# State and outputs of a head in one product of 64 columns in a chunked gated-delta walk

**Profiler page.** How to read it: one execution, slowest core, us unless ns; L and a number is a source line. 1 busy time by engine, 2 the same in 40 slices (tenths; PEclk the granted TensorE clock), 3 DMA queues, 4 the chain that set the end, 5 groups by cost and what they waited for, 6 DMA issues and landing times.

```text
span 608.3 us, 17638 instructions
## 1 busy us (share of the span) xinstructions
PE 443.9 (73%) x7544; PEld 263.1 (43%) x7544; DVE 418.9 (69%) x823; ACT 293.9 (48%) x690; POOL 141.6 (23%) x249
## 2 busy tenths in 40 slices
PE   3768888798998999897429835628936677777855
PEld 2433343333333332342329822425535666675644
DVE  6786678788888989842413345679995997553498
ACT  2706576777787878856003305653314421232142
POOL 4013233213201121314523435107000710000020
PEclk9957899999999999978559986978968755855968
DMA  3566362162224210000137930000000000000002
GB/s 99 158 147 115 107 106 69 39 106 110 58 46 108 74 21 4 15 1 16 44 98 196 260 98 1 2 1 3 2 1 3 5 3 4 4 4 5 0 2 69
DMA packets 46835, 33.53 MB, mean 55 GB/s; under 512 B 9510, under 2 KB 44070, under 8 KB 46630
## 3 DMA queue, kind: packets, MB, share of 16 engines
q1 hardware_dynamic: 45734, 30.18, 19.9%
q0 software_dynamic: 1024, 2.23, 1.1%
HBM read 20.21 MB, written 11.80 MB: 53 GB/s over the span
## 4 chain that ended last, share of the span: by engine, by line
PE 44%; DVE 29%; ACT 11%; issue 7%; DMA 6%; POOL 2%; SPq 2%; ACTq 0%; DVEq 0%; POOLq 0%
PE ps L703 10%; DVE mx L895 6%; PE ps L684 6%; DVE mt L1871 5%; PE ps L646 4%; ACT PR L801 4%; DVE Mp L1873 4%; PE ps L1132 3%; DMA KS<-Dk 3%; PE ps L1157 2%; PE ps L1552 2%; DVE bst L255 2%; PE ps L1636 2%; PE ps L283 1%; ACT OT L815 1%
## 5 line engine op out<-in xcount | busy, mean ns | idle before, releaser
L895 DVE TENSOR_REDUCE mx<-ps 128x2 f32<-128x1024 f32 (+3 forms) x160 | 172.2, 1114 | 40.4 <-PE ps L652 28.0
L801 ACT ACTIVATE PR<-ps 128x512 f32<-128x512 f32 (+3 forms) x384 | 166.3, 491 | 59.5 <-PE ps L684 56.5
L703 PE MATMUL ps<-PR,VX 128*9 128x256 f32 (+4 forms) x1408 | 98.4, 353 | 8.3 <-ACT OT L815 4.5
L646 PE MATMUL ps<-KS,QS 48*128 48x512 bf16 (+3 forms) x384 | 65.0, 346 | 15.7 <-DVE mx L895 7.6
L684 PE MATMUL ps<-QS,KS 51*128 51x512 bf16 (+3 forms) x384 | 66.7, 343 | 9.9 <-ACT PR L801 7.3
L546 POOL TENSOR_SCALAR_AFFINE_SELECT PR<-PR 128x512 f32<-128x512 f32 x64 | 40.7, 636 | 107.5 <-ACT PR L801 107.4
L684 PEld LDWEIGHTS ps<-QS,KS 51*128 51x128 bf16 x384 | 18.8, 93 | 73.4 <-ACT PR L801 59.0
L703 PEld LDWEIGHTS ps<-PR,VX 128*9 128x9 f32 x1408 | 21.2, 89 | 44.2 <-issue 16.0
L283 PE MATMUL ps<-ident,XN 128*128 128x128 f32 x48 | 11.1, 381 | 34.4 <-ACT XN L1290 18.4
L652 PE MATMUL ps<-maskW,eyeW 64*128 64x128 bf16 (+1 forms) x512 | 33.0, 219 | 0.0
L652 PEld LDWEIGHTS ps<-maskW,eyeW 64*128 64x128 bf16 x512 | 26.2, 104 | 13.2 <-issue 2.9
(11 more groups left out here) (269 smaller groups left out, 863.3 us busy)
## 6 DMA issues: line engine op xcount, KB each, us to landing
W1s<-in_L_ffn_W_dram SPq DMA_DIRECT2D x16, 256.0 KB, 3.4
W2s<-in_L_ffn_W_dram SPq DMA_DIRECT2D x16, 256.0 KB, 4.3
QS<-Dq SPq DMA_DIRECT2D x6, 384.0 KB, 6.0
KS<-Dk SPq DMA_DIRECT2D x6, 384.0 KB, 9.1
Dq<-QP SPq DMA_DIRECT2D x4, 384.0 KB, 2.6
Dk<-KP SPq DMA_DIRECT2D x4, 384.0 KB, 3.3
BT<-places SPq DMA_DIRECT2D x4, 288.0 KB, 4.1
X<-in_L_attn_x_dram SPq DMA_DIRECT2D x4, 256.0 KB, 3.9
```

Of the source, the lines that this page charges most:

```text
L646: mm = nc.tensor.matmul(o[:, j, z * w:z * w + w], QS[rows, 2 * b + c, g, a, qi * P:qi * P + P], KS[rows, 2 * b + k0 // QH, g, a, 0:w], sta ...
L703: mm = nc.tensor.matmul(bank(PVB)[32 * e:32 * e + HD + 1, 512 - w + lo:512 - w + lo + n_q], VX[:, b * BPB + kb, 4 * g + e, :], PR[:, tile_ ...
L801: nc.scalar.activation(PR[:, k % SLOTS, e, 0:w], sbank(r)[:, 0:w], ACT.Exp).then_inc(a_sr, 1)
L895: nc.vector.tensor_reduce(o, x, AX.X, ALU.max, negate=True).then_inc(a_vr, 1)
```

**Old kernel.**

| | before |
|---|---|
| time, median of 3 runs | 610.22 us |
| profiled execution's own time | 610.08 us |
| its span | 608.3 us |
| PE busy | 443.9 us (73%) |
| DVE busy | 418.9 us (69%) |
| ACT busy | 293.9 us (48%) |
| POOL busy | 141.6 us (23%) |
| inversion of the second half on DVE (chain of waits) | 485.58 to 510.4 us |
| second walk (timeline of PE and ACT) | 528 to 558.5 us |
| mean granted clock of the whole execution | 0.832 |
| granted clock in 486 to 514 us, 520 to 528, 528 to 558.5, 558.5 to 576 | 0.50, 1.00, 0.53, 0.84 |

**Computes.**

```python
q, k = _l2norm(q), _l2norm(k)
def step(S, inp):
    qt, kt, vt, bt, gt = inp
    S = S * jnp.exp(gt)[..., None, None]
    u = bt[..., None] * (vt - jnp.einsum('bhk,bhkv->bhv', kt, S))
    S = S + jnp.einsum('bhk,bhv->bhkv', kt, u)
    ot = jnp.einsum('bhk,bhkv->bhv', qt, S)
    return (S, ot)
o = o * jax.lax.rsqrt(jnp.mean(o * o, axis=-1, keepdims=True) + EPS) * g_norm_w
o = o * (g * jax.nn.sigmoid(g))
y = o.reshape(b, l, VALUE_DIM) @ W_so
```

**Modification.** The weights of a product now hold the state part and the output part of a chunk side by side (`KA2` and `AG` get 96 columns: keys, attention, keys again), so that one product of 64 columns writes a head's new state and its outputs. Heads 0 and 1 share the output partitions 0 to 63 and heads 2 and 3 the partitions 64 to 127, each pair in two PSUM banks. One ACT copy of 96 columns per step takes states and outputs into `SO`. The outputs of the first half go from there to `Os` by eight DMAs, those of the second half by small DVE copies. The write strengths (sigmoid of `W_b`) are multiplied into key rows `KB` on POOL, turned on DVE and used as weights of the Gram products, instead of being multiplied into the decay matrix and the right sides. The norm weights are multiplied into the output weights `WS` once, instead of into the gates on POOL.

```diff
...
+        def chunk_outputs(b, h, c0, c1, e0):
+            q = h ^ 1
+            return (Os[band(h), b * HC + c0:b * HC + c1, 0:DV],
+                    SO[band(q), b, e0:e0 + c1 - c0, h % 2 * DV:(h % 2 + 1) * DV])
+        def c_sync(sp):
+            sp.wait_ge(c_clr, 1)
+            for b in range(B):
+                sp.wait_ge(c_s[b], HC)
+                for h in range(GH):
+                    sp.dma_start(*chunk_outputs(b, h, 0, HC, 1)).then_inc(c_oe, 16)
...
+        KB = Mp[:, :, :]
+        KA2 = sb("KA2", [P, 2, NH, 96], F32, cctx)
         base2 = sb("base2", [P, NH, 64], F32, cctx)
-        AG = sb("AG", [P, 2, NH, 64], F32, cctx)
-        Wd = sb("Wd", [P, 2, NH, RW], F32, cctx)
+        AG = sb("AG", [P, NH, 96], F32, cctx)
+        Wd = sb("Wd", [P, NH, RW], F32, cctx)
         G0 = sb("G0", [P, NH, DV], F32, cctx)
         GT = (G0[:, :, :], PJ[:, :, 2 * DK + DV:2 * DK + 2 * DV])
-        Sx = sb("Sx", [P, B, NC + 1, DV], F32, cctx)
+        SO = sb("SO", [P, B, HC + 1, 2 * DV], F32, cctx)
...
+                pool.wait_ge(c_kn, hf + 1)
+                nc.gpsimd.tensor_tensor(KB, KN[:, :, :], rowwise(sm[:, hf, 8, :], 32), ALU.mult).then_inc(c_kb, 1)
+                pool.wait_ge(c_pje, NG * (hf + 1))
+                if hf:
+                    pool.wait_ge(c_w, NR)
+                nc.gpsimd.tensor_copy(R[:, :, 0:DV], PJ[:, :, 2 * DK:2 * DK + DV]).then_inc(c_r, 1)
+                pool.wait_ge(c_kbt, hf + 1)
...
+                nc.gpsimd.tensor_tensor(R[:, :, DV:DV + DK], KN[:, :, 0:DK], rowwise(sm[:, hf, 5, :], DK),
+                                        ALU.mult).then_inc(c_r, 1)
                 pool.wait_ge(c_be, hf + 1)
-                pool.wait_ge(c_pje, NG * (hf + 1))
-                if hf:
-                    pool.wait_ge(c_w, NR)
-                nc.gpsimd.tensor_tensor(R[:, :, 0:DV], PJ[:, :, 2 * DK:2 * DK + DV], rowwise(sm[:, hf, 8, :], DV),
-                                        ALU.mult).then_inc(c_r, 1)
-                nc.gpsimd.tensor_tensor(R[:, :, DV:DV + DK], KN[:, :, 0:DK], rowwise(sm[:, hf, 9, :], DK),
-                                        ALU.mult).then_inc(c_r, 1)
-                nc.gpsimd.tensor_tensor(KA2[:, hf, :, 0:DK], KN[:, :, 0:DK], rowwise(sm[:, hf, 6, :], DK), ALU.mult
-                                        ).then_inc(c_kd, 1)
+                for at in (0, 64):
+                    nc.gpsimd.tensor_tensor(KA2[:, hf, :, at:at + DK], KN[:, :, 0:DK], rowwise(sm[:, hf, 9, :], DK),
+                                            ALU.mult).then_inc(c_kd, 1)
...
-                pool.wait_ge(c_gg, hf + 1)
-                nc.gpsimd.tensor_tensor(GT[hf], PJ[:, :, 2 * DK + DV:2 * DK + 2 * DV],
-                                        gn[:, :].unsqueeze(1).to_broadcast([P, NH, DV]), ALU.mult).then_inc(c_gw, 1)
...
-            for k in range(HC):
-                outputs(pe, k)
...
-                                          KQ[band(h), n, 0:32], KQ[band(h), n, :], start=True, stop=True)
+                                          KT2[band(h), n, :], KQ[band(h), n, :], start=True, stop=True)
...
-        def state_bank(k, b):
...
+        def state_banks(k, b):
+            i = 2 + 2 * b if k > HC and k % 2 else 6 * b
+            return ps[:, i:i + 2, 0:DV]
+        def entry(k):
+            return k if k <= HC else k - HC - 1
+        def step_part(k, b, lhs, rhs, start):
+            n = b * HC + k % HC
+            for s in range(2):
+                for h in (s, 2 + s):
+                    mm = nc.tensor.matmul(state_banks(k, b)[64 * (h // 2):64 * (h // 2) + 64, s, :],
+                                          lhs(h, n, slice(32 * s, 32 * s + 64)), rhs(h, n, s), start=start, stop=not start)
+            return mm
+        def from_chunk(k, b):
+            return step_part(k, b, lambda h, n, w: KA2[band(h), k // HC, n, w],
+                             lambda h, n, s: Wd[band(h), n, 0:DV], True)
+        def from_state(k, b):
+            return step_part(k, b, lambda h, n, w: AG[band(h), n, w],
+                             lambda h, n, s: SO[band(h), b, entry(k), s * DV:(s + 1) * DV], False)
 
         def state_steps(pe, hf):
             if hf == 0:
                 pe.wait_ge(c_zs, 4)
                 pe.wait_ge(c_gs, 2)
-            for b in range(B):
-                state_adds(pe, hf * HC, b)
             for c in range(HC):
                 k = hf * HC + c
                 for b in range(B):
-                    n = b * HC + c
-                    pe.wait_ge(c_age, 4 * hf + n // 8 + 1)
+                    if c % 4 == 0:
+                        pe.wait_ge(c_age, 4 * hf + c // 4 + 1)
                     if k:
                         pe.wait_ge(c_s[b], k)
-                    for h in range(GH):
-                        mm = nc.tensor.matmul(state_bank(k, b)[band(h), 0:DV], AG[band(h), hf, n, 0:32],
-                                              Sx[band(h), b, k, :], start=False, stop=True)
-                    mm.then_inc(c_sp[b], 1)
-                    if c + 1 < HC:
-                        state_adds(pe, k + 1, b)
-                if hf:
-                    outputs(pe, k)
-        def outputs(pe, k):
...
+                    if hf == 0 or c == 0:
+                        from_chunk(k, b)
+                    from_state(k, b).then_inc(c_sp[b], 1)
+                    if hf and c + 1 < HC:
+                        if c == 0:
+                            pe.wait_ge(c_age, 8)
+                        from_chunk(k + 1, b)
...
-            for g in range(2):
-                copy_outputs(act, 0, g)
...
         def copy_states(act, k):
             for b in range(B):
                 act.wait_ge(c_sp[b], k + 1)
-                nc.scalar.activation(Sx[:, b, k + 1, :], state_bank(k, b)[:, 0:DV], ACT.Copy).then_inc(c_s[b], 1)
-        def copy_outputs(act, hf, g):
...
+                if k == HC:
+                    act.wait_ge(c_oe, 16 * B * GH)
+                nc.scalar.activation(SO[:, b, entry(k + 1), :].rearrange("p (s v) -> p s v", s=2), state_banks(k, b),
+                                     ACT.Copy).then_inc(c_s[b], 1)
...
+            for j in range(2):
+                nc.vector.tensor_scalar(WS[:, j, :], WS[:, j, :], gnc[:, j:j + 1], None, ALU.mult).then_inc(c_so, 1)
...
+            dve.wait_ge(c_ot, 1)
+            take_outputs(dve, v, 0, 8)
             scaled_outputs(dve, v, 1, 0, 8)
+            take_outputs(dve, v, 8, HC - 2)
+            take_outputs(dve, v, HC - 2, HC)
...
-            nc.vector.tensor_tensor(KN[:, :, 0:DK], PJ[:, :, DK:2 * DK], rowwise(rs[:, :, 1], DK), ALU.mult)
+            nc.vector.tensor_tensor(KN[:, :, 0:DK], PJ[:, :, DK:2 * DK], rowwise(rs[:, :, 1], DK), ALU.mult
+                                    ).then_inc(c_kn, 1)
+            dve.wait_ge(c_kn, hf + 1)
             v.fence(nc.vector.tensor_tensor(QN[:, :, 0:DK], PJ[:, :, 0:DK], rowwise(rs[:, :, 0], DK), ALU.mult))
             nc.vector.transpose(KQ[:, :, 0:32], KN[:, :, :]).then_inc(c_n, 1)
             nc.vector.transpose(KQ[:, :, 32:64], QN[:, :, :]).then_inc(c_kq, 1)
+            dve.wait_ge(c_kb, hf + 1)
+            if hf:
+                dve.wait_ge(c_w, NR)
+            nc.vector.transpose(KT2[:, :, :], KB).then_inc(c_kbt, 1)
...
-            v.fence(nc.vector.tensor_tensor(Ed[:, :, :], rowwise(gsum[:, 0, :], 32), Et[:, :, :], ALU.subtract))
+            v.fence(nc.vector.tensor_tensor(Ed[:, :, :], Et[:, :, :], rowwise(gsum[:, 0, :], 32), ALU.subtract))
...
-            nc.vector.tensor_tensor(s(9), s(8), s(5), ALU.mult).then_inc(c_be, 1)
+            nc.vector.tensor_tensor(s(9), s(8), s(6), ALU.mult).then_inc(c_be, 1)
             dve.wait_ge(c_ed, hf + 1)
-            v.fence(nc.vector.transpose(Et[:, :, :], Ed[:, :, :]))
-            v.fence(nc.vector.tensor_tensor(Ed[:, :, :], Ed[:, :, :], rowwise(s(8), 32), ALU.mult))
...
-                nc.vector.tensor_tensor(KA2[:, hf, n, 32:64], gram[:, n, 32:64], Et[:, n, :], ALU.mult
+                nc.vector.tensor_tensor(KA2[:, hf, n, 32:64], gram[:, n, 32:64], Ed[:, n, :], ALU.mult
...
-                v.fence(nc.vector.tensor_tensor(m, Lp[:, r0, r0 + 1:CH].unsqueeze(2).to_broadcast([P, r, w]),
+                v.fence(nc.vector.tensor_tensor(m, Lp[:, r0 + 1:CH, r0].unsqueeze(2).to_broadcast([P, r, w]),
...
-                n = slice(8 * g, 8 * g + 8)
-                nc.vector.tensor_tensor(AG[:, hf, n, :], base2[:, n, :],
-                                        bank(2 + g).rearrange("p (n c) -> p n c", c=64), ALU.subtract).then_inc(c_age, 1)
+                to, fro = quarter(AG[:, :, :], g), quarter(base2[:, :, :], g)
+                x = bank(2 + g).rearrange("p (b c w) -> p b c w", b=B, w=64)
+                nc.vector.tensor_tensor(to[:, :, :, 0:64], fro, x, ALU.subtract)
+                nc.vector.tensor_tensor(to[:, :, :, 64:96], fro[:, :, :, 0:32], x[:, :, :, 0:32], ALU.subtract
+                                        ).then_inc(c_age, 1)
+        def take_outputs(dve, v, c0, c1):
```

(99 more changed lines are left out.)

**Effect.** The kernel now needs 2.9% less time.

| | before | after |
|---|---|---|
| time, median of 4 runs each | 610.01 us | 593.17 us (590.44 to 593.86) |
| ratio, with its 95% interval | | 0.9708 (0.9668 to 0.9748) |
| span of the profiled execution | 608.3 us | 592.0 us |
| normed keys of the first half to last transpose of the second inversion (start to start, DVE) | 406.34 to 511.93: 105.6 us | 406.91 to 506.92: 100.0 us |
| from there to the end of the layer's last addition | to 578.45: 66.5 us | to 562.22: 55.3 us |

The two stretches give 5.6 and 11.2 us; the normed keys began 0.6 us later, so 16.2 of the 16.3 us between the spans are accounted for. Both are used for every kernel, because the part ahead of this layer moved by up to 5 us between executions of like code.

The account below looks back on a forecast made before the run. The prediction took the second walk to bound the stretch from the second solve until the outputs are normed. It summed 610.2 - 9 (tail) - 3 (before and in the inversions) to 598.5 us, range 592 to 606.

Parts of the forecast that it names:

- a second walk at the cost of states alone: Second walk, after the second solve: instruction count of states alone, sixteen steps about 18.5 us instead of 30.5, 12 us less.
- the stretch before it: Before each inversion and in its first operation: net 1 to 2 us less for each half, 3 us in the sum.
- The rival in the forecast: Second walk: heads sharing columns don't run together, walk stays 30 us, other work adds about 3: 613 us; chance slower 0.05.
- DVE would take over: Second walk's end: DVE's own program ends some 8 us after the shorter walk would let it start the last part.
- the tail at 8 to 9 us: From the second walk to the end: 9 to 10 us gained, less 1.
- The last norm: DVE after the second walk: start put at 552 to 553 instead of 559.51.
- the 24 DVE copies: Second walk: DVE copies the outputs in 24 small operations, about 6 us.
- The wait for the last square root: Tail: the 3.38 us wait for ACT nearly goes, because the first half's mixing no longer stands before the square root.
- the 1 us charged: Tail: 1 us taken off the gain for four more subtractions and a lower clock in the last mixing.
- the held operation: Inversion's first operation: 3.13 us for 31 elements, seemingly held back by POOL's multiplication, which goes.
- fear of the new key product: Before each inversion: POOL's new key product can hold back DVE's query product in the same way; no size given.
- The first walk and its outputs give nothing: First walk: it and its outputs lie beside the inversion, so shortening them gains nothing.

**Why the prediction was right, and what it had wrong.**

**Main cause: TensorE's instruction count in the second walk.** The forecast was 598.5 us (592 to 606), mostly from a second walk at the cost of states alone. Measured were 593.17 us. The tail, from the last transpose of the second inversion to the layer's last addition, fell from 66.5 to 55.3 us, and with each 64-column product split in two again, all else left changed, it was 65.6 and the kernel took 600.9 us; split in the first walk alone, 56.3 and 593.75. The walk halved its products from 32 to 16 a step. Each product stands in the trace as two matmuls and two weight loads (1,024 matmul records fewer for 512 output products), so a step went from 128 instructions to 64. The forecast's mechanism held. Its time was 5.3 us too high and the range held by 1.2 us, since the two terms below, the tail and the stretch before it, were both put too low. The rival in the forecast, that two heads sharing columns would not run at once, fell: a step takes 0.85 us, and the array's busy time went from 20.89 to 14.54 us.

**What the products cost is not array time alone.** With the split products the array is busy 14.33 us, as with the whole ones, but the walk takes 28.5 us instead of 21.2. It stops for 1.6 to 2.4 us after every 256 instructions, with nothing to wait for that the profile shows, and the instruction queue moves 8 blocks in the walk instead of 4. The kernel before had such holes too (0.7 to 1.6 us), and its walk was as long (28.6 us) with the array busy 20.89 us: where the array needed less, the holes grew. In all three kernels TensorE went on after a hole every 3.5 to 4.2 us. So the two long walks were set by their number of blocks of 256 instructions, and not by the array; after the change the fewer blocks and DVE's 4.28 us, told below, fill the walk. That loading the blocks makes the holes is the reading that fits, and was not tried by itself. The Trainium skill, "Runtime: NRT & Kernel Launch", section "Instruction fetch mechanics", says that the instruction memory is refilled in blocks of 256 instructions; the trace agrees with the spacing. The same section calls the fetch mostly hidden; these walks of tiny products disagree, with holes of 0.7 to 2.4 us, and the measurement decides.

**The walk was mis-sized, the tail nearly right.** The walk was to give 12 us and gave 7.4 (28.6 to 21.2), since ACT stands still for 4.28 us in it, waiting for the sums of squares that DVE makes of the first eight chunks. That costs little: DVE has no pause from 528.8 us to the last output transpose, and with its first eight copies left out (2.91 us) the tail was 3.4 us shorter. The forecast saw that DVE would take over. It put the tail at 8 to 9 us, measured were 11.2. The last norm was to start 6.5 to 7.5 us sooner; counted from the inversion's end it started 7.9 us sooner (47.6 us to 39.7), although the 24 DVE copies, put at 6 us, took 7.2 (2.91 and 4.25). What the forecast does not name is DVE's wait for the square root of the first half, 3.15 us before and 0.34 after. The wait for the last square root, 3.38 us, went whole. Of the 1 us charged, the four more subtractions were there and are inside the 7.9 (DVE's first norm began 16.1 us after the last transpose's start instead of 15.2); a slower last mixing was not: from the last output transpose's end to the last addition it takes 8.1 us before and after. The sum on record is off too: 610.2 - 9 - 3 makes 598.2 and not 598.5, and it takes the upper end of the 8 to 9.

**Before the inversions the gain was larger than forecast: 5.6 us instead of 3.** The first operation of each inversion (3.13 and 3.17 us) was held by POOL's gate multiplication. With that multiplication alone removed it took 0.19 us, and the stretch to the second inversion's end was 5.9 us shorter. The forecast named this; its terms make 4.6 us for each half (1.25 + 1.63 - 1.2 on DVE and 2.9 for the held operation), and it kept 1 to 2 of them for fear of the new key product. Measured were 2.8 for each. That product did no harm to DVE's query product (0.96 us, which had started first); POOL was the one that waited (2.68 us). But two DVE operations on the decay matrix took 2.23 and 2.39 us instead of 1.86 and 1.22 beside POOL's next operations. So the write strengths in the key rows come out even: from the normed keys to the last transpose the kernel took 99.7 us with POOL's gate multiplication alone removed and 100.0 with everything. The Trainium skill, "SBUF — State Buffer", section "Who interferes with whom", says that a DVE operation with two SBUF inputs contends with a GpSimd operation that reads SBUF, and calls the contention an exclusive lock; the 3.13 us on DVE that end with POOL's 3.16 (at 427.08 and 427.03) agree.

**"The first walk and its outputs give nothing" failed in combination.** Left out alone, 14 of 16 of the first half's output products moved the time by 1.1 us (ratio interval 0.9955 to 1.0003). With POOL's multiplication gone as well, the kernel was 8.1 us faster instead of 2.8. In the kernel before, these output products ended at 511.8 us and the second inversion, with the transpose that follows it, at 513.8: a second chain nearly as long, which takes back a part of what a shorter inversion gives. With the multiplication alone gone, the products ended at 506.13 and the transpose at 505.45, and the tail grew from 66.5 to 69.8 us, 1.9 of it before the second walk and 1.4 from there on; the 1.4 are not traced further. The change shortens both chains (TensorE stood 10.95 us before the second solve instead of 2.09), so nothing is seen to take back a part of the 5.6 us. How much of the 11.2 us of the tail would be there without the shorter inversion was not tried.

**What to carry to other kernels.**

Where tiny products follow each other, count TensorE's instructions, not only its array time: a wider product that writes two results halves them. Where the products are shorter than their instructions take to come, the trace shows holes by "issue" at a fixed spacing in instructions, and faster products only make the holes longer. Before trusting that work is hidden, look at how soon it ends before the chain that hides it; two nearly equal chains give their gain only together. A POOL operation put where its own engine is idle can still stand in DVE's way: compare its end with the end of a DVE operation that is too long for its size.

**What the runs showed of the hardware beyond that.**

- At a granted clock of 0.50 groups of eight matmul records (four heads) followed each other every 0.16 us with weights of 32 columns and every 0.21 us with 64, though both stream 48 columns. Heads that share output columns did not take turns: two turns at the pace of 0.16 us would have been 0.32. The pace of 0.21 makes 0.43 us for the two parts of a step of one sequence.
- Sixteen records of split products went in the time of eight whole ones (timeline of PE, 532.43 to 532.60 and 532.60 to 532.81 us): this fits different column halves of the same rows running at once too.
- A state copy by ACT took 0.25 us for 96 columns in two banks; 48 columns in one bank had taken 0.21.
